# Layer 1 exponentials stored head innermost, with one sum over heads, and three of four banks subtracted on VectorE

**Trace summary.** One profiled execution on the slowest core, in us unless ns is written; L12 is line 12 of the kernel. 1 busy time (PEld: TensorE's weight loads), 2 busy tenths in 40 slices (PEclk: granted clock), 3 DMA queues, 4 the chain that ended last, 5 costly groups with the idle time before them and its releaser, 6 DMA issues.

```text
span 1572.0 us, 26375 instructions
## 1 busy us (share of the span) xinstructions
PE 1352.4 (86%) x9414; PEld 837.3 (53%) x9415; DVE 860.1 (55%) x1721; ACT 501.4 (32%) x1074; POOL 562.9 (36%) x568
## 2 busy tenths in 40 slices
PE   7999999999956999999997799899998428999970
PEld 3666666666643555555554455555554314666650
DVE  4566666616563000000002699999999595555546
ACT  2343343332211222222221333334443213444430
POOL 4232230301003111111113366777677234555540
PEclk8999999999967999999998899999998558999995
DMA  8210000012071000000002600000000501222226
GB/s 270 64 29 19 19 19 19 11 45 87 22 268 43 20 27 21 26 23 23 23 20 94 222 20 20 20 20 20 20 21 11 182 1 61 77 80 78 77 73 197
DMA packets 62413, 94.10 MB, mean 60 GB/s; under 512 B 6672, under 2 KB 43352, under 8 KB 62352
## 3 DMA queue, kind: packets, MB, share of 16 engines
q1 hardware_dynamic: 53040, 67.81, 13.7%
q0 software_dynamic: 9312, 25.44, 5.3%
HBM read 75.59 MB, written 17.63 MB: 59 GB/s over the span
## 4 chain that ended last, share of the span: by engine, by line
PE 61%; DVE 25%; issue 6%; DMA 3%; SPq 2%; ACT 1%; POOL 1%; DVEq 0%; POOLq 0%; ACTq 0%
PE PS L1800 7%; PE PS L2010 7%; PE PS L1812 7%; PE PS L1841 7%; DVE head_max L1328 5%; DVE work L1304 4%; PE PS L1528 3%; PE PS L1690 3%; PE PS L1443 3%; PE PS L1454 3%; PE PS L1678 2%; PE PS L1589 2%; PE PS L1549 2%; DVE work L1305 2%; DVE arena L1335 2%
## 5 line engine op out<-in xcount | busy, mean ns | idle before, releaser
L515 POOL TENSOR_TENSOR arena<-arena,head_sum 121x800 f32<-121x800 f32 (+1 forms) x96 | 182.6, 1922 | 109.6 <-DVE head_sum L1312 108.9
L369 POOL DMA_INDIRECT work<-tokens,token_of_row x97 | 94.2, 971 | 273.0 <-PE PS L1787 257.7
L1249 DVE TENSOR_TENSOR work<-work,PS 128x512 f32<-128x512 f32 x32 | 22.0, 688 | 233.4 <-PE PS L1812 233.4
L376 POOL DMA_INDIRECT pairs_y<-work,pair_of_row x97 | 95.7, 987 | 142.8 <-ACT work L744 141.9
L964 DVE TENSOR_REDUCE neg_max<-PS 100x2 f32<-100x722 f32 x128 | 114.7, 908 | 56.0 <-PE PS L1528 55.0
L1800 PE MATMUL PS<-arena,work 128*128 x516 | 130.5, 385 | 0.0
L2010 PE MATMUL PS<-arena,work 128*128 x260 | 123.9, 599 | 0.0
L1812 PE MATMUL PS<-arena,work 128*128 x256 | 121.5, 596 | 0.0
L1841 PE MATMUL PS<-arena,work 128*128 x256 | 115.1, 592 | 0.0
L1528 PE MATMUL PS<-arena 32*100 32x361 f32 x512 | 108.8, 504 | 2.7 <-DVE neg_max L964 1.7
L1443 PE MATMUL PS<-arena 128*128 128x361 f32 x256 | 96.1, 508 | 15.4 <-DMA arena<-in_L_xattn_wk 7.8
(11 more groups left out here) (281 smaller groups left out, 2543.4 us busy)
## 6 DMA issues: line engine op xcount, KB each, us to landing
arena<-in_L_ffn_w SPq DMA_DIRECT2D x40, 512.0 KB, 9.1
arena<-in_ctx_t SPq DMA_DIRECT2D x32, 361.0 KB, 3.0
arena<-in_L_ffn_wg SPq DMA_DIRECT2D x8, 1024.0 KB, 8.0
arena<-pairs_y SPq DMA_DIRECT2D x8, 800.0 KB
arena<-in_L_ffn_w SPq DMA_DIRECT2D x16, 256.0 KB, 8.6
tokens<-arena SPq DMA_DIRECT2D x8, 400.0 KB
work<-pairs_y SPq DMA_DIRECT2D x16, 200.0 KB
arena<-in_L_xattn_w SPq DMA_DIRECT2D x2, 1024.0 KB, 9.8
```

The source lines that it names most:

```text
L376: nc.gpsimd.indirect_dma_start(out=YS[l], out_offset=bass.IndirectOffsetOnAxis(ap=PAIR[:, i:i + 1], axis=0), in_=wk(3584 + (i % 2) * D, D) ...
L515: nc.gpsimd.tensor_tensor(e, e, r.to_broadcast([kn, H, TQ // 2]), ALU.mult).then_inc(sem("p_done1"), 1)
```

**Old kernel.**

- time, median of 3 runs: 1574.83 us (1574.01 to 1575.09)
- profiled execution: its own time: 1573.98 us
- profiled execution: span: 1572.0 us
- busy in the span: TensorE 86%, VectorE 55%, ScalarE 32%, GpSimd 36%
- mean granted TensorE clock: 0.93 of full speed

**Reference program.**

```python
def _L1_xattn_ref(query, key, value, Wq_w, Wq_b, Wk_w, Wk_b, Wv_w, Wv_b, Wo_w, Wo_b):
    Q = query @ Wq_w.T + Wq_b
    K = key @ Wk_w.T + Wk_b
    V = value @ Wv_w.T + Wv_b
    Qh, Kh, Vh = (split_heads(Q), split_heads(K), split_heads(V))
    energy = jnp.einsum('bhqd,bhkd->bhqk', Qh, Kh) * scale
    attn = jax.nn.softmax(energy, axis=1)
    out = jnp.einsum('bhqk,bhkd->bhqd', attn, Vh)
    out = out.transpose(0, 2, 1, 3).reshape(b, -1, D_MODEL)
    return out @ Wo_w.T + Wo_b
...
x = x + jnp.tanh(g_xattn[1]) * _L1_xattn_ref(_layernorm(x, axis=-1), ctx_1024, ctx_1024, ...)
```

**Change tried.**

`EH` becomes (query, head): the 16 heads of one query are adjacent, and the 100 queries of one head are 64 bytes apart. The tree of four additions becomes one reduction over the innermost axis. VectorE subtracts the maximum in banks 0, 1 and 2, TensorE in bank 3 alone; ScalarE's two exponentials take 400 elements from PSUM and 1200 in SBUF, where each took 800. GpSimd's multiplication and the values matmuls read the new order, and semaphore counts follow.

```diff
--- before.py
+++ after.py
@@ -164,7 +164,7 @@
         BVO = AR[:, A_BC + 2 * D:A_BC + 3 * D].bitcast(BF16)
         ONE3 = OHX[:, 3, :]
         NEG = ar(A_BC + 3 * D, P)
-        EH = [ar(A_E + 1600 * i, QUAD, QUAD * TQ) for i in range(3)]
+        EH = [ar(A_E + 1600 * i, TQ, H) for i in range(3)]
         LG = wk(3328, 256).rearrange("p (t e) -> p t e", e=E1)
         ATV = [AT[:, i, :].rearrange("p (k t) -> p k t", k=KD) for i in range(2)]
 
@@ -510,9 +510,9 @@
                     for i in range(2):
                         pool.wait_ge(sem("rcp_done1"), 6 * b + 2 * ch + i + 1)
                         t = slice(i * TQ // 2, (i + 1) * TQ // 2)
-                        e = EH[ch][0:kn].rearrange("p a (h t) -> p (a h) t", h=QUAD)[:, :, t]
-                        r = SMH[0:kn, ch, t].rearrange("p (a t) -> p a t", a=1)
-                        nc.gpsimd.tensor_tensor(e, e, r.to_broadcast([kn, H, TQ // 2]), ALU.mult).then_inc(
+                        e = EH[ch][0:kn, t, :]
+                        r = SMH[0:kn, ch, t].unsqueeze(2)
+                        nc.gpsimd.tensor_tensor(e, e, r.to_broadcast([kn, TQ // 2, H]), ALU.mult).then_inc(
                             sem("p_done1"), 1)
                     if ch == 1 and more:
                         blockdiag(1, b + 2, par, wait)
@@ -786,11 +786,13 @@
                     if not first:
                         act.wait_ge(sem("pv_done1"), 3 * (b - 1) + ch + 1)
                     act.wait_ge(sem("neg_done1"), 3 * b + ch + 1)
-                    nc.scalar.activation(EH[ch][0:kn, 2:4, :], PS[0:kn, 2:4, 0:N4], ACT.Exp).then_inc(sem("psum_exp1"), 1)
+                    nc.scalar.activation(EH[ch][0:kn, :, 12:16], PS[0:kn, 3, 0:N4].rearrange("p (h t) -> p t h", h=QUAD),
+                                         ACT.Exp).then_inc(sem("psum_exp1"), 1)
                     if ch == 2 and te is not None:
                         logit_copy(te)
-                    act.wait_ge(sem("sub_done1"), 6 * b + 2 * ch + 2)
-                    nc.scalar.activation(EH[ch][0:kn, 0:2, :], EH[ch][0:kn, 0:2, :], ACT.Exp).then_inc(sem("exp_done1"), 1)
+                    act.wait_ge(sem("sub_done1"), 9 * b + 3 * ch + 3)
+                    e = EH[ch][0:kn, :, 0:12]
+                    nc.scalar.activation(e, e, ACT.Exp).then_inc(sem("exp_done1"), 1)
                     if ch == 0 and not last:
                         k_evac(1, b + 1, 1 - par, 0)
                         k_evac(1, b + 1, 1 - par, 1)
@@ -1294,17 +1296,12 @@
             apply(NQ - 1, X)
 
 
-            ch1 = Chain(dve, sem("attn_chain1"))
 
             def head_sum(b, c):
 
                 kn = KCH[c][1]
                 dve.wait_ge(sem("exp_done1"), 3 * b + c + 1)
-                e, s8, s4, s2 = EH[c][0:kn], wk(0, 800)[0:kn], wk(800, 400)[0:kn], wk(1200, 200)[0:kn]
-                ch1(nc.vector.tensor_tensor(s8.rearrange("p (a n) -> p a n", a=2), e[:, 0:2], e[:, 2:4], ALU.add))
-                ch1(nc.vector.tensor_tensor(s4, s8[:, 0:400], s8[:, 400:800], ALU.add))
-                ch1(nc.vector.tensor_tensor(s2, s4[:, 0:200], s4[:, 200:400], ALU.add))
-                nc.vector.tensor_tensor(SMH[0:kn, c, :], s2[:, 0:TQ], s2[:, TQ:2 * TQ], ALU.add).then_inc(
+                nc.vector.tensor_reduce(SMH[0:kn, c, :], EH[c][0:kn], axis=AX.X, op=ALU.add).then_inc(
                     sem("hsum_done1"), 1)
                 dve.wait_ge(sem("hsum_done1"), 3 * b + c + 1)
                 for i in range(2):
@@ -1331,9 +1328,10 @@
                     if not first:
                         dve.wait_ge(sem("pv_done1"), 3 * (b - 1) + c + 1)
 
-                    for bk in range(2):
-                        ins = nc.vector.tensor_tensor(EH[c][0:kn, bk, :].rearrange("p (h t) -> p h t", h=QUAD), s4[:, bk],
-                                                      MXH[0:kn].unsqueeze(1).to_broadcast([kn, QUAD, TQ]), ALU.subtract)
+                    for bk in range(3):
+                        ins = nc.vector.tensor_tensor(EH[c][0:kn, :, 4 * bk:4 * bk + 4],
+                                                      s4[:, bk].rearrange("p h t -> p t h"),
+                                                      MXH[0:kn].unsqueeze(2).to_broadcast([kn, TQ, QUAD]), ALU.subtract)
                         ins.then_inc(sem("sub_done1"), 1)
                     if c or not first:
                         head_sum(*((b, c - 1) if c else (b - 1, 2)))
@@ -1342,11 +1340,8 @@
 
             attn1(0, 0, True, False)
             with dve.Fori(0, (NT - 2) // 2) as r:
-                ch1.begin(18 * r + 6)
                 for h in range(2):
                     attn1(2 * r + h + 1, 1 - h, False, False)
-                assert ch1.n == 18
-            ch1.begin(18 * ((NT - 2) // 2) + 6)
             attn1(NT - 1, 1, False, True)
             head_sum(NT - 1, 2)
             wo_add1(NT - 1, 1)
@@ -1873,8 +1868,8 @@
                     for bk in range(4):
                         if k == 0 and (c or not first):
 
-                            if bk < 2:
-                                pe.wait_ge(sem("sub_done1"), 2 * n - 1 + bk)
+                            if bk < 3:
+                                pe.wait_ge(sem("sub_done1"), 3 * n - 2 + bk)
                             else:
                                 pe.wait_ge(sem("psum_exp1"), n)
                         rows = slice(32 * bk, 32 * bk + 32)
@@ -1886,7 +1881,7 @@
 
                 kn = KCH[c][1]
                 pe.wait_ge(sem("hmax_done1"), 3 * b + c + 1)
-                for bk in (2, 3):
+                for bk in (3,):
                     ins = mm(PS[0:kn, bk, 0:N4].rearrange("p (h t) -> p h t", h=QUAD), NEG[0:kn, 0:kn],
                              MXH[0:kn].unsqueeze(1).to_broadcast([kn, QUAD, TQ]), start=False, stop=True,
                              skip_group_check=True)
@@ -1901,9 +1896,8 @@
                 for g in range(8):
                     q, c8 = g % 4, g // 4
                     for j in range(2):
-                        e = (2 * c8 + j) * TQ
                         ins = mm(PS[32 * q:32 * q + 32, 4 + c8, 0:TQ], VP[par][0:kn, c, j, 32 * g:32 * g + 32],
-                                 EH[c][0:kn, q, e:e + TQ],
+                                 EH[c][0:kn, :, 4 * q + 2 * c8 + j],
                                  start=(c == 0 and j == 0), stop=(c == 2 and j == 1), skip_group_check=True)
                 ins.then_inc(sem("pv_done1"), 1)
 
@@ -1985,7 +1979,7 @@
             values1(NT - 1, 1, 2)
             pe.wait_ge(sem("wo_added1"), NT)
             wo_proj(1, NT - 1, 1)
-            pe.wait_ge(sem("sub_done1"), 6 * NT)
+            pe.wait_ge(sem("sub_done1"), 9 * NT)
             pe.wait_ge(sem("ln_out"), 5 * NQ + 1)
             for c in range(KD):
                 for t in range(12, NT):
```

**Predicted.** VectorE was taken to bound layer 1's attention: some 0.6 us saved a chunk, about 29 us in 48 chunks, with 1 us given back for later exponentials: 1574.8 - 29 + 1 = 1547 us, range 1536 to 1563.

**After the run.** Run time went down by 2.6%.

The changed kernel takes 1533.62 us (median of 4, 1533.20 to 1536.87) against 1574.42 us: ratio 0.9741, 95% interval 0.9722 to 0.9760, some 41 us less. The forecast was 1547 us with a range of 1536 to 1563: faster, as said, but by more than the range allows. Timed again later, beside other runs of the kernel before, it took 1536.91 us against 1573.08 us: ratio 0.9775, interval 0.9758 to 0.9791, 36 us less.

What follows compares the result with a forecast made beforehand.

Steps and rivals of the forecast that it cites:

- VectorE sets the end of layer 1's attention: Layer 1's attention, 48 chunks: in a tile of 20.01 us VectorE is busy for 19.15 us, TensorE for 18.02.
- The terms of the sum: VectorE's chunk: tree of 3.03 us becomes a 1.76 us reduction, saving 1.27; third subtraction adds 0.53; net 0.74 us.
- the discount: VectorE's net of 0.74 us a chunk lowered to some 0.6 where the tree ran faster; about 29 us in 48 chunks.
- exponentials that start later: Layer 1's exponentials start one subtraction later: a few us given back, entered as 1 us in the sum.
- Inner strides should not cost VectorE time: VectorE's strided access is free, as the maximum already reads its banks across strides at about 1.1 ns an element.
- TensorE will have about 15 us of work in a tile of 18.3: TensorE drops two of four instructions of the maximum's matmul, near 0.51 us each, 1 us a chunk, and can follow.
- The strongest way to a slower kernel: Values matmuls reading a column every 64 bytes take three times 0.93 us; tile 20.7 us, near 1586 us; slower 0.08.

**Why the prediction was right in kind and short in size.**

**What the change was worth, and by what.** The kernel fell from 1574.4 to 1533.6 us, and in a second timing from 1573.1 to 1536.9. The main cause is VectorE's sum over heads: one reduction over 16 adjacent exponentials takes 1.84 us of a chunk (one of 48 blocks of keys, three for each of 16 tiles of queries) where four additions took 2.98 with their gaps, 1.14 us less in each. It needs the other two parts: over the old order the same reduction took 3.08 us, and with two banks instead of three subtracted on VectorE the kernel took 1574.4 us. The third subtraction of the maximum on VectorE gave back 0.48. Chunks became 0.71 us shorter (6.85 to 6.14, mean of 46), 32.8 us; the first chunk and the tail of the attention, from the last maximum on, gave 3.5 more.

**VectorE sets the end of layer 1's attention: right, before and after.** In the changed kernel its maximum, subtractions, sum and reciprocals follow each other without a gap, the maximum never waits in the steady part, and with the tree put back into it VectorE's chunk grew by 0.47 us and the kernel by 27.7.

**The terms of the sum: near.** The forecast took 1.76 us for the reduction by the row of the maximum (measured 1.81), 3.03 for the tree by one chunk (mean 2.98) and 0.53 for the third subtraction (0.48): 0.74 net, where the means give 0.66.

**The step that failed: the discount.** From 0.74 the forecast went down to "some 0.6" because the tree ran faster in some chunks, and took another 1 us off for exponentials that start later. Both were guesses, and neither came: chunks became 0.71 us shorter, 0.11 more than the discounted 0.6. Chunks with a fast tree (2.3 to 2.5 us) are balanced by chunks in which it met more of GpSimd's work (up to 4.08 us), so the mean is near the chunk that was read. Gaps and waits shrank by another 0.05 us a chunk. And the tail, where every instruction counts, grew shorter by 2.5 us, not longer: at the end of the kernel before, the last tree's first two additions took 1.75 and 2.17 us beside GpSimd, by the chain of waits:

```profile
1223.16 1.75 DVE work L1304
1224.93 2.17 DVE work L1305
1228.37 3.75 POOL arena L515 x2
```

48 x 0.6 - 1 is 28 us; 32.8, 1.0 for the first chunk and 2.5 for the tail are 36.3. Of the 13.4 us between the forecast and the 1533.6 measured, the discount is thus 5.0 (33.8 against 28.8), and the guess for the late exponentials, with the tail, 3.5. The rest, some 5 us, does not lie in layer 1's attention in either trace; where it lies in the executions that were not profiled is open. The second timing, 1536.9 us, is 10 us below the forecast. Its profiled execution reached the first maximum of layer 1 4.6 us later than that of the first, after 40 us at a mean granted clock of 0.87, where the first had 1.00 and the kernel before 0.87.

**"Inner strides should not cost VectorE time": true of the subtractions, false as a rule.** The subtractions write runs of four heads 64 bytes apart; two of them took 1.06 us as before, and the third added 0.48. But the one reduction over the old order, 400 bytes from one element to the next in SBUF, took 3.08 us, and the kernel with that reduction in place of the tree took 1578.2 us against 1574.0. The row that the forecast argued from, the maximum at 1.76 us, reads PSUM; it says nothing of SBUF. The values matmuls (weights times values), whose columns now lie 64 bytes apart in SBUF, took 347 ns against 249 (median of one instruction). The Trainium skill ("SBUF — State Buffer", Door 1: The DMA port swizzle) says that accesses that each cross to a new 16-byte line of SBUF pay a penalty. The traces agree with it, for VectorE's read and for the values matmuls.

**"TensorE will have about 15 us of work in a tile of 18.3": the slack was overrated.** The forecast took 1 us a chunk off for two dropped instructions of the maximum's matmul at 0.51 us each; instructions of that matmul overlap, and two fewer freed 0.67 us (1.51 to 0.84). In the kernel before with three banks subtracted on VectorE as its only change, TensorE was busy for 17.4 us of a tile, not 15. In the changed kernel the values matmuls took 1.57 us of a chunk besides, not 0.93, and TensorE shows 18.5 us busy in a tile of 18.5. TensorE follows by a hair: with a second bank's subtraction given back to it in the changed kernel (1.51 us for the maximum's matmul instead of 0.84, and 0.84 us of exponentials ahead of the scores instead of 0.50), chunks took 6.98 us, VectorE waited up to 1.94 us for scores, and the time was 1574.4 us. So the bank moved to VectorE is worth nothing by itself (1575.0 us in the kernel before), and the whole gain when the sum is fast. The strongest way to a slower kernel, values matmuls three times as long, was the right place to look: they became 1.7 times as long, 0.64 us more a chunk, and the 0.67 us freed from the maximum's matmul paid for it.

**What the forecast did not see: GpSimd.** Its multiplication of the weights fell from 1.93 to 1.55 us, and by the order: it took 1.90 in the old order with one reduction, and 1.55 in the new order with the tree. The tree of the kernel before lost time to it: its first addition took 0.98 us alone and up to 2.73 beside GpSimd. An addition that started beside a multiplication already at work took what was left of that, plus 0.85 us: 1.68 us with 0.83 left, 2.36 with 1.51, 2.73 with 1.88. Where an addition ran as a multiplication started (at 1010.73 us), the addition took 0.98 us and GpSimd's pair 4.60 in place of 3.75. The reduction, with one SBUF input, took 1806 to 1820 ns in all 48 chunks, with GpSimd at work or not. The Trainium skill ("SBUF — State Buffer", SBUF: two separate sides) says that a VectorE instruction with two SBUF inputs and a GpSimd instruction that reads SBUF lock each other out of a shared port pair for a whole instruction. The additions and the reduction agree with it. With the tree kept but in the new order and three banks on VectorE, the kernel took 1564.6 us, where the same in the old order took 1575.0.

**What stays open.** Why GpSimd is faster on 50 x 16 adjacent elements than on 16 runs of 50 was not tried. How the difference between the two timings of the changed kernel, 3.3 us, divides between the clock of the first 40 us and the rest is not settled, nor is why the tree put back cost 27.7 us where 48 chunks at 0.47 are 23. The new order with tree and two banks was not run.

**What to carry to other kernels.**

Look for two engines that are nearly full in the same stage: then the parts of a change are not worth what they cost or save one by one (here the reduction alone lost 4 us and the moved bank alone gave nothing), and the part that only moves work decides whether the saving can be taken. Put the axis that VectorE reduces innermost in SBUF, and take the price of a strided read from a row of the same memory. When a forecast has worked out a net from rows, average the row over the stage before discounting it by guess.

**What the runs showed of the hardware.**

- A reduction of VectorE over 1600 elements in SBUF took 1.81 us with the elements adjacent and 3.08 us with 400 bytes between them; from PSUM across strides it took 1.76 us.
- Matmuls that read 100 columns 64 bytes apart, four column groups at once, took 1.57 us for 32 instructions, against 0.93 us for adjacent columns.
- A VectorE addition of two SBUF inputs (800 elements) took 0.98 us alone and up to 2.73 us beside GpSimd's multiplication, by what was left of the multiplication when it started; one reduction of a single input took 1.81 us each time, beside it or not.
